# Softmax probabilities placed over the first half of their scores

### What does this kernel compute?

```python
Q = x @ W1 + b1; K = x @ W2 + b2; V = x @ W3 + b3
attn = softmax(einsum('bse,bte->bst', Q, K) / sqrt(1024))
x = layernorm(x + einsum('bst,bte->bse', attn, V) @ W4 + b4)
y = einsum('bsi,oi->bso', quant8(x), ternary(weight))     # scales left out
x = layernorm(x + y)
# x: (16, 4096, 1024) float32, all weights 1024 x 1024
```

### What does the change do?

`Pb` no longer has a place of its own: it is allocated and released before `scor`, so both begin at the same address, and `Pb` covers `scor[:, 0:2048]`. The exponential reads `scor` and writes over its first half. Evictions `jp` 0 and 1, which write that half, now wait for the preceding tile's transposes (`jp` 0 for quarters 0 and 1, `jp` 1 for quarters 2 and 3); the exponential's own wait for them goes. Two temporaries of the last tile move to the second half of `scor`. The buffers allocated behind (`PT`, `attn`, `x1b`) lie 8 KB lower; nothing else uses the 8 KB given up.

```diff
@@ buffers
         with ExitStack() as c2:
+            with ExitStack() as cp:
+                Pb = sb("Pb", [128, S], BF16, cp)
             scor = sb("scor", [128, S], F32, c2)
-            Pb = sb("Pb", [128, S], BF16, c2)
             PT = sb("PT", [128, NST, 128], BF16, c2)
...
-        x1L, qL = scor[:, 0:D], scor[:, D:2 * D]
+        x1L, qL = scor[:, 2 * D:3 * D], scor[:, 3 * D:4 * D]
@@ vector: scores_out(T, jp)
                 if jp == 0 and T > 0:
                     e.wait_ge(exp_ac, T)
+                if jp < 2 and T > 0:
+                    e.wait_ge(pt_ld[2 * jp], 16 * T)
+                    e.wait_ge(pt_ld[2 * jp + 1], 16 * T)
                 e.wait_ge(s_mm, T * 8 + jp * 2 + 2)
@@ scalar: expo(T)
                 e.wait_ge(negm_dv, T + 1)
-                if T > 0:
-                    for q in range(4):
-                        e.wait_ge(pt_ld[q], 16 * T)
                 e.activation(out=Pb[:], in_=scor[:], func=AF.Exp, scale=INV32,
```

### What did one profiled run look like?

How to read it: one execution, slowest core, us unless ns; L and a number is a source line. 1 busy time by engine, 2 the same in 40 slices (tenths; PEclk the granted TensorE clock), 3 DMA queues, 4 the chain that set the end, 5 groups by cost and what they waited for, 6 DMA issues and landing times.

```text
span 2523.2 us, 33172 instructions; the slowest of 8 cores (2513.3 to 2523.2 us)
## 1 busy us (share of the span) xinstructions
PE 2472.8 (98%) x11319; PEld 1124.4 (45%) x11545; DVE 1506.0 (60%) x3100; ACT 452.3 (18%) x558; POOL 117.1 (5%) x162
## 2 busy tenths in 40 slices
PE   7999999999999999999999999999999999999998
PEld 3444444444444444444444444444444444444443
DVE  2644546666666666666667434666666666666666
ACT  1121021111112111111222002111111111111112
POOL 2000000000000000000000000000000000000000
PEclk9999999999999999999999999999999999999999
DMA  9943133433333333333576102333333333333332
GB/s 161 186 124 111 55 84 84 84 84 84 84 84 84 84 84 84 84 84 84 113 170 160 59 1 55 79 89 87 87 86 87 86 87 86 88 88 87 84 80 63
DMA packets 404150, 229.23 MB, mean 91 GB/s; under 512 B 342800, under 2 KB 377616, under 8 KB 403472
## 3 DMA queue, kind: packets, MB, share of 16 engines
q1 hardware_dynamic: 367376, 149.22, 25.6%
q0 software_dynamic: 36320, 75.51, 13.4%
q10 hardware_dynamic: 288, 2.36, 0.3%
HBM read 113.78 MB, written 54.53 MB: 67 GB/s over the span
## 4 chain that ended last, share of the span: by engine, by line
PE 96%; DVE 1%; DMA 1%; issue 1%; ACT 0%; POOL 0%; DVEq 0%; ACTq 0%; SPq 0%; POOLq 0%
PE ps L343 35%; PE ps L317 34%; PE ps L303 9%; PE ps L330 8%; PE ps L230 6%; PE ps L213 2%; PE ps L392 1%; DMA w2s<-w2t 1%; PE ps L175 1%; DMA aqT<-aqb 0%; ACT Pb L962 0%; DVE scor L612 0%; PE ps L162 0%; PE ps L400 0%; PE ps L196 0%
## 5 line engine op out<-in xcount | busy, mean ns | idle before, releaser
L317 PE MATMUL ps<-xT,qtt 128*128 128x512 bf16 x3983 | 896.4, 379 | 9.7 <-DVE VP L586 1.9
L343 PE MATMUL ps<-VP,PT 128*128 128x512 bf16 x4029 | 891.0, 379 | 4.7 <-DVE attn L733 1.1
L317 PEld LDWEIGHTS ps<-xT,qtt 128*128 128x128 bf16 x4096 | 400.5, 98 | 487.9 <-issue 5.6
L343 PEld LDWEIGHTS ps<-VP,PT 128*128 128x128 bf16 x4096 | 400.7, 98 | 484.6 <-issue 1.6
L612 DVE TENSOR_SCALAR_CACHE_REDUCE scor<-ps 128x1024 f32<-128x1024 f32 x256 | 312.6, 1222 | 323.6 <-PE ps L317 315.1
L962 ACT ACTIVATE Pb<-scor,stats 128x4096 bf16<-128x4096 f32 x64 | 237.4, 3710 | 603.2 <-DVE stats L687 603.2
L330 PE MATMUL ps<-wqT,aqT 128*128 128x512 fp8e4 x992 | 225.6, 381 | 2.8 <-DMA aqT<-aqb 2.8
L303 PE MATMUL ps<-Wv,xT 128*128 128x512 bf16 x1003 | 220.4, 379 | 1.1
L733 DVE SCALAR_TENSOR_TENSOR attn<-ps,stats,r2b 128x512 f32<-128x512 f32 x128 | 96.1, 750 | 208.3 <-PE ps L343 195.5
L944 ACT ACTIVATE stats<-stats,epsln 128x1 f32<-128x1 f32 x63 | 18.5, 294 | 1039.7 <-DVE stats L631 1039.7
L586 DVE TENSOR_TENSOR VP<-ps,bob 128x512 bf16<-128x512 f32 x128 | 87.4, 690 | 115.5 <-PE ps L303 115.5
(11 more groups left out here) (140 smaller groups left out, 1209.1 us busy)
## 6 DMA issues: line engine op xcount, KB each, us to landing
r2b<-xt POOLq DMA_DIRECT2D x64, 512.0 KB, 4.2
out<-x SPq DMA_DIRECT2D x63, 512.0 KB, 2.9
xT<-xf POOLq DMA_DIRECT2D x16, 1024.0 KB, 25.5
qts<-VP SPq DMA_DIRECT2D x32, 512.0 KB, 7.2
qtt<-qts POOLq DMA_DIRECT2D x64, 256.0 KB, 4.4
r2b<-wt SPq DMA_DIRECT2D x16, 512.0 KB, 3.4
PT<-Pb SPq DMA_TRANSPOSE x256, 3.1
w1s<-w1t POOLq DMA_DIRECT2D x4, 512.0 KB, 13.9
```

The lines of the kernel that those rows point to most:

```text
L317: mm = e.matmul(ps[:, j % 4, :], qtt[:, i % 2, c, :], xT[:, c, j * TBW:(j + 1) * TBW], start=(c == 0), stop=(c == 7))
L343: mm = e.matmul(ps[:, 4 + h, :], PT[:, c, :], VP[:, c, h * TBW:(h + 1) * TBW], start=(c == 0), stop=(c == NST - 1))
```

### How long did it take before?

| | before |
|---|---|
| median of 3 runs | 2525.38 us |
| profiled execution, its own time | 2524.88 us |
| its span, slowest core | 2523.2 us |
| span of the 8 cores | 2513.3 to 2523.2 us |
| TensorE matmul busy | 2472.8 us (98%) |
| VectorE busy | 1506.0 us (60%) |
| ScalarE busy | 452.3 us (18%) |
| chain that ended last | PE 96%, DVE 1%, DMA 1%, issue 1% |
| score matmuls (L317) | 896.4 us busy, 9.7 us idle before them |
| score evictions (L612) | 256 of 1222 ns |
| exponentials (L962) | 64 of 3710 ns |

### What was predicted before the run?

The prediction took TensorE, 98% busy, to bound the kernel. Added waits in the second tile of two batches, 2 x 4.4 = 8.8 us, on 2525.4 us made 2534 us, between 2526 and 2545.

### What happened to the run time?

Change in run time: +0.49%.

The changed kernel is slower by 0.49%: the ratio to the kernel before is 1.0049, with a 95% interval of 1.0036 to 1.0061. In times, the changed kernel took 2536.30 to 2540.38 us in four runs, the kernel before 2523.49 to 2525.38 us in three, so the difference is some 12 us.

What follows compares the result with a forecast made beforehand.

Steps and rivals of the forecast that it cites:

- Nothing won by dropping the exponential's wait: Ahead of the exponential: the four removed waits were for the preceding tile's transposes, long over, so nothing is gained.
- Steady tiles gain no wait: First two evictions of steady tiles: transposes land by 1805.2 at the longest, the second eviction starts only at 1806.88.
- a wait in nearly all tiles: Rival: transposes landing over 12.7 us after issue, each further us costing 62 us, about 2590; slower over 2%, chance 0.03.
- The second tile's wait: Second tile of each batch: eviction moves by 4.4 us, TensorE idles 5.2 us, not 0.8; two batches make 8.8 us.
- the third and fourth transposes: Second tile of each batch: landing by 327.8, they beat the matmuls that next need the second eviction, about 329.8.
- a drop of the clock after the idle stretches: Scores behind the two idle stretches: at worst both 7.07 us score runs doubled, which would only make 2548 us.
- within 2%: Whole kernel: time within 2% of the kernel before, chance 0.96; faster had 0.01, slower 0.03.

### Why was the prediction right about the place and short in the size?

The main cause: in the second tile of each batch the first score eviction has to wait until two transposes of the first tile have landed, and TensorE waits for that eviction, 5.50 to 5.64 us over cores and batches in place of 0.81 to 1.04. The two waits add 9.3 us, and the clock that falls meanwhile another 4.1 us (medians of eight cores). Together that is 13.4 us on a core, from 57.4 to 70.8 us between the first scores and the first product of the two batches, against some 12 us, 0.49%, measured on the whole. Both halves of the proof were run: with the first tile's probabilities kept apart the loss was gone (ratio 0.9999, 0.9989 to 1.0009), and with the wait put alone into the kernel before it was there in full (1.0058, 1.0042 to 1.0074).

**Nothing won by dropping the exponential's wait: right.** The prediction held that the exponential's own wait for the transposes was long over. In both kernels the last step of VectorE's row maximum, and no transpose, released all 64 exponentials, and each took 3.71 us.

**Steady tiles gain no wait: right.** It set the landing of the last transpose (3.1 us, at most 5.3) against the second eviction, 7.2 us behind the start of the scores. After the change those offsets were the same, the longest landing was 5.5 us, and only four evictions of 256 waited for a transpose, two in the second tile of each batch. The rival on that side, a wait in nearly all tiles, needed landings of over 12.7 us by the prediction; redone from the same trace it is nearer 12.2 us, since the matmuls that reuse the banks start 13.6 us behind the last transpose and the eviction takes 1.4 us of that. Either is far above 5.5.

**The second tile's wait: right, a little short.** Predicted was a shift of the eviction by 4.4 us and a wait of 5.2 us; the eviction waited 8.82 us in place of 4.08, a shift of 4.74, and TensorE 5.55. The sum took 3.1 us for a landing, the median over all tiles; the four transposes in a row at this place had a median of 3.3. Over two batches that is 9.3 us in place of 8.8. As forecast, the third and fourth transposes held up no matmul: TensorE waited for an eviction only once per batch.

**The clock: the step that failed.** The prediction named a drop of the clock after the idle stretches, priced it only at its worst (both 7.07 us score runs doubled, 2548 us in all), and left it out of the sum: a term put at nothing without a reason. The drop was the rule here: in the second tile of both batches, on all eight cores, the score run behind the wait, 32 matmuls that take 7.07 us at full clock, took 8.43 to 10.00 us, half of them 9.35 us or more. On the slowest core, in the first batch, the granted clock was 0.50 in the first 4.6 us of that run. That is some 2 us for each wait, 4.1 us for the two. Of the 4.6 us between the 8.8 us forecast and the 13.4 us found at this place, 4.1 are the clock's and 0.5 the later landing's. With the wait filled by 22 matmuls whose result nothing uses the clock stayed at 1.00, the run took 7.07 us, and only the 9.3 us were left; so it was the idle stretch that lowered the clock. The Trainium skill says the same in "TensorE: Matmul & The Clock Gate", Part 1, where 1.2 GHz is the level of an idle array and 2.4 GHz that of a busy one. The trace agrees: 0.50 behind an idle stretch of 5.5 us, and 1.00 where matmuls filled it.

**The chances.** The time, 2536 to 2540 us, lies in the range of 2526 to 2545 us, and within 2%, which had 0.96. No step of the working gave that range its bounds, so that it held says little for the working. The forecast itself, 2534 us, was some 4 us too low, because the price of the clock stood beside the sum and not in it.

### What carries over to other kernels?

A shared buffer costs time where the least work stands between one use and the next. In this staggered pipeline that was not the steady state but the second tile, in which the product that usually stands between two uses is missing: cost the first tiles one by one. When a sum contains a new idle stretch of TensorE of several us, add what the matmuls behind it take at the lower clock, from a row at each level; here that was some 2 us behind a wait of 5.6 us, and nothing behind one of 1 us. And the profile's count of waits (four of 256) tells in one line whether a new wait binds everywhere or in a few places. If it is few, those tiles can be kept apart at no cost in time; here it freed no memory, since the tile kept apart needed the 8 KB again.

### What did the runs show of the hardware?

- The lower clock began within a wait and outlasted it. In the 5.50 us stretch the granted clock was 0.81 on average, in the next 4.60 us it was 0.50. The records of the weight loads show it too: in the changed kernel they start 0.42 to 0.43 us apart at that level (lines below), where 32 matmuls in 7.07 us make 0.22. How long it lasted differed between cores and batches: the score run took from 8.43 to 10.00 us after waits that were alike to 0.14 us; what sets it is not shown here.

```profile
326.64 0.15 PEld L318 LDWEIGHTS ps<-xT,qtt 128*128 128x128 bf16 x1 [0.28 <-issue]
327.06 0.15 PEld L318 LDWEIGHTS ps<-xT,qtt 128*128 128x128 bf16 x1 [0.28 <-issue]
...
327.49 0.15 PEld L318 LDWEIGHTS ps<-xT,qtt 128*128 128x128 bf16 x1 [0.28 <-issue]
```

- Waits of 0.8 to 1.0 us at the same place, in the kernel before, left the score run at 7.07 us on all cores.
- An exponential that writes bf16 over the first half of the f32 scores it is reading took 3.71 us, as with a place of its own.
